# A bidirectional state-space block on 8 cores: partition halves hold two heads of one sequence instead of two sequences

### What does this kernel compute?

```python
def _ssd(xh, dt, A, Bm, Cm):
    cum = jnp.cumsum(dt * A, axis=1)
    diff = cum[:, :, None, :] - cum[:, None, :, :]
    decay = jnp.where(mask[None, :, :, None], jnp.exp(diff), 0.0)
    scores = jnp.einsum('bln,bsn->bls', Cm, Bm)[..., None] * decay * dt[:, None, :, :]
    return jnp.einsum('blsh,bshp->blhp', scores, xh)

def _mamba2(x, Win, Wconv, bconv, dt_bias, A_log, D, gn_w, Wout):   # x is rmsnorm'd; 8 heads of 16
    zxbcdt = x @ Win
    z = zxbcdt[..., :DIN]                                            # DIN = 128
    xBC = jax.nn.silu(_causal_conv(zxbcdt[..., DIN:DIN + CONVDIM], Wconv, bconv))
    xh, Bm, Cm = ...                                                 # 128, 16 and 16 columns of xBC
    dt = jax.nn.softplus(zxbcdt[..., -NHEADS:] + dt_bias)
    y = _ssd(xh, dt, A, Bm, Cm) + rev(_ssd(rev(xh), rev(dt), A, rev(Bm), rev(Cm)))
    y = y + D[None, None, :, None] * xh
    y = _rmsnorm(y.reshape(b, l, DIN) * jax.nn.silu(z), gn_w)
    return y @ Wout
```

### Which lines change?

The partition halves of the decay exponents, the scores and x now hold two heads (hh = 0, 1) of the same sequence; the sequence b is in the columns. z, the gated result, its squares and the output become one tile per sequence with all 128 channels, so the sums and the output projection are one 64-wide matmul for each sequence in place of two accumulating 128-wide ones, and the add that joined the squares is gone. The scores still come out with the sequences in the partition halves; VectorE writes each of them, scaled, to both halves, in four operations. In the own call four small DMAs per group do that. Decay and x matmuls are split in two by their output partitions. The decay rows are read from DRAM in one DMA instead of two.

```diff
-        GM = [SQ[:, 1024 + 512 * i:1536 + 512 * i] for i in range(2)]
+        GM = [sb(f"pair_scores{i}", 2 * BANK) for i in range(2)]
+        GM_OF_B = SQ[:, 1024:1536]
...
         def decay_rows(eng, g, k, name):
 
-            for b in range(NB):
-                rows = kept[NAMES.index(name), g].rearrange("j (h b x) n -> b (j h) (x n)", b=NB, x=2)[b]
-                eng.dma_start(LHS[k][g % 2][32 * k + 6:32 * k + 30, :].rearrange("p (u b l) -> p u b l", b=NB, l=L)[
-                    :, :, b, :], rows.rearrange("p (u l) -> p u l", l=L)).then_inc(sg(f"{PARTS_OF[k]}{g % 2}"), 16)
-
-        def decay_cols(eng, g, k, name, halves=range(NB), done=None):
-
-            for b in halves:
-                at = 32 * k + 3 * b
-                cols = kept[NAMES.index(name), g].rearrange("j (h b x) n -> b j h (x n)", b=NB, x=2)[b]
-                eng.dma_start(RHS[k][g % 2][at:at + 3, :].rearrange("j (h n) -> j h n", h=8), cols).then_inc(
+            rows = kept[NAMES.index(name), g].rearrange("j (r x) n -> (j r) (x n)", x=4)
+            eng.dma_start(LHS[k][g % 2][32 * k + 6:32 * k + 30, :], rows).then_inc(sg(f"{PARTS_OF[k]}{g % 2}"), 16)
+
+        def decay_cols(eng, g, k, name, heads=range(2), done=None):
+
+            for hh in heads:
+                at = 32 * k + 3 * hh
+                cols = kept[NAMES.index(name), g].rearrange("j (t h) n -> h j t n", h=2)[hh]
+                eng.dma_start(RHS[k][g % 2][at:at + 3, :].rearrange("j (t n) -> j t n", t=16), cols).then_inc(
                     sg(done or f"{PARTS_OF[k]}{g % 2}"), 16)
 
-        def own_cols(eng, g, k, halves=range(NB), done=None):
-
-            for b in halves:
-                at = 32 * k + 3 * b
-                cols = kept_own[k, :, g].rearrange("j (h b x) n -> b j h (x n)", b=NB, x=2)[b]
-                place = RHS[k][g % 2][at:at + 3, :].rearrange("j (h n) -> j h n", h=8)[:, :, 0:128]
-                eng.dma_start(place, cols).then_inc(
-                    sg(done or f"{PARTS_OF[k]}{g % 2}"), 16)
+        def own_cols(eng, g, k, heads=range(2), done=None):
+
+            for hh in heads:
+                at = 32 * k + 3 * hh
+                for x_ in range(2):
+                    cols = kept_own[k, :, g].rearrange("j (r x h) n -> x h j r n", x=2, h=2)[x_, hh]
+                    place = RHS[k][g % 2][at:at + 3, :].rearrange("j (r n) -> j r n", r=8)[:, :, 64 * x_:64 * x_ + 64]
+                    eng.dma_start(place, cols).then_inc(sg(done or f"{PARTS_OF[k]}{g % 2}"), 16)
+
...
+        def pair_rows(t, u, hh):
+
+            at = 512 * (u // 4) + 256 * hh + L * (u % 4)
+            return t[:, at:at + L]
+
+        def by_sequence(t):
+
+            return t.rearrange("p (b h l) -> p b h l", b=NB, l=L)
+
+        def scores_of(u):
+
+            a = L * (u % 8)
+            return GM[u // 8 % 2].rearrange("p (b n) -> p b n", b=NB)[:, :, a:a + L].unsqueeze(2).broadcast_to([128, NB, 4, L])
 
...
+                def spread_scores(g):
+
+                    if c != OWN_CALL:
+                        return
+                    sp.wait_ge(sg("gm_ready"), c * NGROUP + g + 1)
+                    for b in range(NB):
+                        for hh in range(2):
+                            place = own_gm[64 * hh:64 * hh + 64, :].rearrange("p (u b l) -> p u b l", b=NB, l=16)[
+                                :, 8 * g:8 * g + 8, b, :]
+                            scores = GM_OF_B[64 * b:64 * b + 64, 128 * g:128 * g + 128].rearrange("p (u l) -> p u l", l=16)
+                            sp.dma_start(place, scores).then_inc(sg(f"gm_spread{g % 2}"), 16)
+
                 rows_of_x(0)
+                if groups > 1:
+                    rows_of_x(1)
                 keep_decays(sp, "M", c)
                 sp.wait_ge(sg("decay_frames"), 128)
                 sp.wait_ge(sg("stored_M"), (c + 1) * 48)
...
-                    mm(bank[z_banks[i]], W(f"wz{i % 2}"), xn_group(i // 2), start=True, stop=True).then_inc(
-                        sg("z_psum"), 1)
+                    at = 64 * (i % 2)
+                    mm(bank[z_banks[i]], W("wz")[at:at + 64, :], xn_group(i // 2)[at:at + 64], start=True, stop=True,
+                       tile_position=(at, 0), skip_group_check=True).then_inc(sg("z_psum"), 1)
...
                         for at, w in ((3, wxa), (1, wxb)):
                             for b in range(NB):
-                                last = mm(bank[3][64 * b:64 * b + 64, 128 * j:128 * j + 128],
-                                          XS[(k // 2) % 2][b][:, PADL * q + at:PADL * q + at + L], w, start=False,
-                                          stop=(at == 1), tile_position=(0, 64 * b), skip_group_check=True)
+                                for hh in range(2):
+                                    h, to = slice(64 * hh, 64 * hh + 64), 128 * j + 64 * b
+                                    last = mm(bank[3][h, to:to + 64],
+                                              XS[(k // 2) % 2][b][:, PADL * q + at:PADL * q + at + L], w[:, h],
+                                              start=False, stop=(at == 1), tile_position=(0, 64 * hh),
+                                              skip_group_check=True)
...
                     cols = RHS[k][r].rearrange("p (h n) -> p h n", h=8)[:, :, a:a + L]
-                    return mm(bank[u % 3], LHS[k][r][:, 2 * a:2 * a + 128], cols, start=(k == 0), stop=(k == 1),
-                              skip_group_check=True)
+                    for hh in range(2):
+                        last = mm(bank[u % 3][64 * hh:64 * hh + 64, :], pair_rows(LHS[k][r], u % 8, hh), cols, start=(k == 0),
+                                  stop=(k == 1), tile_position=(0, 64 * hh), skip_group_check=True)
+                    return last
...
-                    for hd in range(2):
+                    for b in range(NB):
                         for by, first_ in ((Dhalf, True), (MM[u % 3], False))[skip_in:]:
                             for h4 in range(4):
-                                h = 4 * hd + h4
-                                a = 256 * hd + 64 * j
+                                r = 4 * b + h4
+                                a = 256 * b + 64 * j
                                 last = mm(bank[4 + k % 2][32 * h4:32 * h4 + 32, a:a + 64],
-                                          xs[:, 32 * h:32 * h + 32], by[:, 64 * h:64 * h + 64],
+                                          xs[:, 32 * r:32 * r + 32], by[:, 64 * r:64 * r + 64],
                                           start=first_ or skip_in, stop=not first_, tile_position=(0, 32 * h4),
                                           skip_group_check=True)
                     last.then_inc(sg("y_psum"), 1)
 
+                def of_sequence(out_, b, weights, tokens):
+
+                    return mm(out_[64 * b:64 * b + 64, :], weights, tokens, start=True, stop=True,
+                              tile_position=(0, 64 * b), skip_group_check=True)
+
                 def sum_squares(g):
 
-                    joined = g < groups - 2
-                    if joined:
-                        pe.wait_ge(sg("squares_joined"), past("squares_joined", c) + g + 1)
+                    pe.wait_ge(sg("gated_squared"), past("gated_squared", c) + g + 1)
+                    if g < groups - 2:
                         pe.wait_ge(sg("z_ready"), past("z_ready", c) + 2 * g + 4)
                         if g >= 1:
                             pe.wait_ge(sg("scaled"), past("scaled", c) + g)
                     else:
-                        pe.wait_ge(sg("gated_squared"), past("gated_squared", c) + g + 1)
                         pe.wait_ge(sg("gm_ready"), c * NGROUP + groups)
-                    for hd in range(1 if joined else 2):
-                        last = mm(bank[sum_bank(g, groups)], C("ssum"), squares[g % 2][hd], start=(hd == 0),
-                                  stop=(joined or hd == 1))
+                    for b in range(NB):
+                        last = of_sequence(bank[sum_bank(g, groups)], b, C("ssum")[:, 0:64], squares[g % 2][b])
                     last.then_inc(sg("squares_psum"), 1)
 
                 def project_out(g):
@@ -982,9 +1033,8 @@
                     else:
                         pe.wait_ge(sg("x_ready"), c * 2 * NGROUP + 2 * groups)
                     pe.wait_ge(sg("gated"), past("gated", c) + 2 * g + 2)
-                    for hd in range(2):
-                        last = mm(bank[out_bank(g, groups)], wog[hd], Z2[:, TOK * hd + BANK * g:TOK * hd + BANK * g + BANK],
-                                  start=(hd == 0), stop=(hd == 1))
+                    for b in range(NB):
+                        last = of_sequence(bank[out_bank(g, groups)], b, wog, Z2[:, TOK * b + BANK * g:TOK * b + BANK * g + BANK])
                     last.then_inc(sg("out_psum"), 1)
 
                 def sum_half(half):
@@ -993,9 +1043,9 @@
                     pe.wait_ge(sg("half_squared"), past("half_squared", c) + half + 1)
```

(112 more changed lines are left out.)

67 lines of the change are left out of this document (34 added, 33 removed).

### What does the profiler show before the change?

The page is one execution under the profiler, slowest core; times in us unless marked ns, Lnnn a source line. Parts: engine busy times, 40 slices in busy tenths (PEclk is TensorE's granted clock), DMA queues, the critical chain, the costliest instruction groups (busy, mean ns, idle before and its releaser), DMA issues.

```text
span 1117.7 us, 26106 instructions; the slowest of 8 cores (1107.7 to 1117.7 us)
## 1 busy us (share of the span) xinstructions
PE 876.7 (78%) x10458; PEld 444.8 (40%) x10458; DVE 822.8 (74%) x1281; ACT 743.7 (67%) x1286; POOL 575.1 (51%) x487
## 2 busy tenths in 40 slices
PE   2516676776675589989988998898799889987976
PEld 2302221222211245445544555454355545444643
DVE  2363999999996568766876787787678668765765
ACT  1027787788752658856875886787568768854455
POOL 0001777778887037726742872675167438703123
PEclk9997888889987689999999999999899999997999
DMA  8003544555551553025103402510250043015111
GB/s 267 0 1 48 61 59 65 70 75 76 69 73 18 179 105 65 3 62 107 30 6 96 95 5 54 113 33 3 67 112 18 29 95 75 3 52 105 27 24 30
DMA packets 115553, 69.13 MB, mean 62 GB/s; under 512 B 91161, under 2 KB 96065, under 8 KB 114408
## 3 DMA queue, kind: packets, MB, share of 16 engines
q1 hardware_dynamic: 110920, 64.10, 29.7%
q0 software_dynamic: 4512, 3.36, 1.3%
HBM read 22.62 MB, written 4.44 MB: 24 GB/s over the span
## 4 chain that ended last, share of the span: by engine, by line
PE 34%; DVE 17%; POOL 15%; ACT 14%; issue 13%; DMA 5%; SPq 1%; POOLq 0%; ACTq 0%; DVEq 0%
POOL Z L1594 11%; PE bank L870 8%; PE bank L904 5%; PE bank L956 3%; PE bank L884 3%; PE bank L986 2%; PE bank L974 2%; DMA decays_kept<-extra 2%; DMA SS<-decays_kept 1%; DVE O L2104 1%; ACT bank L1383 1%; PE bank L828 1%; PE bank L997 1%; DVE XP L1940 1%; ACT bank L1490 1%
## 5 line engine op out<-in xcount | busy, mean ns | idle before, releaser
L1874 DVE TENSOR_TENSOR_SCAN Z<-SS,bank 128x512 f32<-128x512 f32 x128 | 154.2, 1206 | 0.0
L1594 POOL TENSOR_TENSOR Z<-Z,folded_weights 128x512 f32<-128x512 f32 x96 | 127.3, 1332 | 48.9 <-DVE Z L1874 48.9
L870 PE MATMUL bank<-folded_weights,work 128*64 128x128 f32 x1856 | 135.2, 293 | 5.6 <-ACT bank L1383 3.3
L1320 ACT ACTIVATE SS<-extra,small 128x504 f32<-128x504 f32 x128 | 90.3, 714 | 52.3 <-DVE Z L1874 49.2
L870 PEld LDWEIGHTS bank<-folded_weights,work 128*64 128x64 f32 x1856 | 108.5, 145 | 36.5 <-issue 32.4
L1648 POOL TENSOR_TENSOR SQ<-SQ,folded_weights 128x512 f32<-128x512 f32 x68 | 85.8, 1271 | 69.8 <-DVE SQ L2215 68.8
L2031 DVE SCALAR_TENSOR_TENSOR work<-SQ,bank 64x512 f32<-64x512 f32 x116 | 79.5, 685 | 46.7 <-ACT SQ L1415 45.2
L1654 POOL TENSOR_TENSOR SQ<-O,SQ 128x512 f32<-128x512 f32 x74 | 97.0, 1314 | 23.6 <-ACT O L1499 22.4
L333 POOL DMA_DIRECT2D decays_kept<-extra x45 | 30.1, 674 | 133.7 <-ACT extra L1373 119.7
L956 PE MATMUL bank<-SQ,work 128*32 128x64 f32 x3200 | 94.0, 223 | 0.3
L756 PE MATMUL bank<-SS,channel_groups 128*128 128x512 f32 x128 | 77.8, 696 | 20.6 <-DVE Z L1874 18.5
(11 more groups left out here) (323 smaller groups left out, 2040.5 us busy)
## 6 DMA issues: line engine op xcount, KB each, us to landing
work<-XP SPq DMA_DIRECT2D x116, 134.0 KB, 2.5
extra<-SQ SPq DMA_DIRECT2D x32, 256.0 KB, 4.8
extra<-work SPq DMA_DIRECT2D x32, 256.0 KB, 5.2
Y<-Y SPq DMA_DIRECT2D x28, 256.0 KB, 4.1
block_weights<-callw SPq DMA_DIRECT2D x8, 735.0 KB, 4.4
decays_kept<-extra POOLq DMA_DIRECT2D x39, 64.0 KB, 3.0
work<-decays_kept SPq DMA_DIRECT2D x88, 24.0 KB
SS<-dec_rhs SPq DMA_DIRECT2D x2, 1024.0 KB, 6.9
```

The source lines that it names most:

```text
L870: last = mm(bank[3][64 * b:64 * b + 64, 128 * j:128 * j + 128], XS[(k // 2) % 2][b][:, PADL * q + at:PADL * q + at + L], w, start=False, s ...
L1320: A(dA[te % 3][:, :, 1:L], dt_wide[te // 2 % 4].rearrange("p (s l) -> p s l", l=L)[:, :, 1:L], ACT.Exp, scale=negA[:, te % S1:te % S1 + 1] ...
L1594: g.tensor_tensor(hc[t_ % 11], hs[t_ % 4], c_rep[k % 2][t_ % 2], ALU.mult).then_inc(sg("s1_hc"), 1)
L1874: v.tensor_tensor_scan(hs[t_ % 4], decay1[t_ % 3], weighed(t_), 0.0, ALU.mult, ALU.add).then_inc(sg("s1_h"), 1)
```

### What were the times without the change?

| | |
|---|---|
| median of 3 runs | 1120.09 us (1119.02 to 1122.71) |
| profiled execution, span of the slowest core | 1117.7 us (cores 1107.7 to 1117.7) |
| PE / PEld busy | 876.7 us (78%) / 444.8 us (40%), 10458 instructions each |
| DVE busy | 822.8 us (74%) |
| ACT busy | 743.7 us (67%) |
| POOL busy | 575.1 us (51%) |
| chain that ended last | PE 34%, DVE 17%, POOL 15%, ACT 14%, issue 13%, DMA 5% |
| DMA packets | 115553, of which 91161 under 512 B |
| DMA from issue to landing (work<-XP) | 2.5 us |
| weight loads of the x projection (L870, 128x64) | 1856 records, 108.5 us busy, 58 ns each |
| scaling of the scores, one 128x512 operation of DVE (L2058) | 0.683 us |
| granted TensorE clock, mean of the cores | 0.925 to 0.932 |

### What was predicted before the run?

TensorE was taken to set the pace mostly in block calls of about 94 us, each ending in one serial chain through it. Terms: -22 - 3 - 18 - 3 + 22 + 9 + 8 = -7, called -10: 1110 us, range 1088 to 1134.

### Did it help?

Change in run time: +1.1%.

The changed kernel takes 1133.68 us (median of 4 runs, 1132.51 to 1134.82) against 1120.93 us before; the ratio is 1.0112, 95% interval 1.0092 to 1.0132. It is slower by 12.8 us.

What follows compares the result with a forecast made beforehand.

Steps and rivals of the forecast that it cites:

- the own call's DMA: Own-rows call: scores go through a DMA landing after about 2.5 us, four times, 2 us counted each: 8 us added.
- the end of a call: Serial TensorE output projection, sum of squares, half sums and half outputs halve: 3.7 us a call, 22 in six, 3 in two short.
- the halved sums and projections: Two full-width matmuls become two 64-wide side by side: 22 and 3 us saved at call ends; projections inside calls also halve.
- the split matmuls: X projection with twice the records at half the columns, plus doubled decay matmuls: 9 us added in all.
- the score writes: VectorE scales scores in four 64x512 operations instead of one: 2.05 us per group, 3.5 us a call on the path, 22 us.
- the 18 inside the calls: Twice a call, VectorE's 1.65 us join disappears and a 1.9 us projection halves: at most 3.5 us a call, 18 us saved.
- the vanished join: VectorE's joining add, 1.65 us, on the chain twice a call, disappears; two of four groups lose it where score writes come.
- The decay rows: Fewer small packets for the decay rows: 3 us saved.

### Why was the prediction wrong: it priced the own call's DMA at its landing, and the end of a call at TensorE's busy time?

The forecast was 10 us faster, 1110 us; the kernel became 12.8 us slower, at 1133.7 us. That lies just within the range given (1088 to 1134), but on the other side. The forecast missed by 23 us: the term for the own call's DMAs was 11 us too low and the gain from the halved sums and projections some 23 us too high, while the split matmuls and the score writes, priced some 19 us too high together, offset a part of it.

**Main cause.** The own call, the seventh of eight, which computes a quarter of the rows, grew from 84.2 to 102.9 us. There the scaled scores are brought to both partition halves not by VectorE, as in the full calls, but by four small DMAs per group. With those DMAs replaced by four 64x128 copies of VectorE per group (0.22 us each) and nothing else altered, the changed kernel took 1115.0 us and the own call 86.7 us: 18.7 us of the kernel, more than the whole loss. Without that one choice the change would have been a gain of 0.6% (ratio to before 0.9937, interval 0.9918 to 0.9957).

**Why it costs 18 us and not 8.** The prediction counted 2 us for each of four groups, from a landing time of 2.5 us. The chain of waits in the own call shows the full round trip (start us, us, what; kernel after, core 7):

```profile
1069.02 1.03 DVE SQ L2180
1070.07 0.59 SPq L619
1070.70 0.62 SPq L619
1071.37 0.62 SPq L619
1072.03 2.06 DMA pair_scores<-SQ
1074.11 0.70 DVE SQ L2222
1074.82 0.07 issue
1074.89 1.71 POOL SQ L1675
1076.59 0.14 issue
1076.73 0.63 PE bank L1138 x27
```

The four DMAs of a group are issued one after another at 0.6 us each; the last of them lands 2.06 us later here, and 3.16 us later in a group on core 3. VectorE scales the scores and needs them in the same slot of its list, so nothing of this is hidden: from the end of the reduction to the multiplication passed 6.28, 6.26, 5.22 and 4.07 us in the four groups of core 3, where it was 1.68, 0.03, 0.03 and 0.03 us. That is 20.0 us more. Before the change the multiplication followed the reduction at once (core 3, last group):

```profile
1054.19 1.03 DVE SQ L2133
1055.24 0.70 DVE SQ L2175
```

With the same DMAs issued by GpSimd the shortest landing was 2.05 us. For a DMA issued by GpSimd, the Trainium skill's page "DMA: Bandwidth & Descriptors", section "Anatomy of one DMA — SWDGE (gpsimd) path", gives a fixed part of about 2.0 us, mostly until the target confirms the last byte; the trace agrees. The price of a round trip here, 4 to 7 us, was two to three times that. The queue was not the main cause: the same DMAs issued by GpSimd left the kernel at 1133.7 us and the waits at 22.6 us in sum; an issue took 0.68 us there and 0.62 us from the sync engine.

While TensorE waited, its clock fell too. Core 3 in the own call (stretch us, its length, busy us and instructions of PE, PEld, DVE, ACT and POOL, granted clock, DMA share, GB/s), before and then after:

```profile
1010.00:1066.00 56.00, 47.39 (x976) 34.35 (x977) 40.14 (x59) 26.77 (x50) 11.14 (x8) 0.92 0.28 57
```

```profile
1010.00:1066.00 56.00, 41.16 (x924) 28.57 (x924) 28.47 (x41) 19.54 (x36) 8.16 (x6) 0.78 0.30 54
```

The granted clock is 0.78 instead of 0.92, a mean between the two levels of 2.4 and 1.2 GHz (all cores: 0.78 to 0.85 instead of 0.85 to 0.94). In the 3.8 us after one of the waits it was 0.52, and a B and C projection took 3.38 us there, where the kernel before had done one in 1.74 us. How much of the 18 us is clock and how much is wait was not separated.

**The end of a call.** The prediction let four serial pieces of TensorE, two for the sums and two for the outputs, halve and so shorten each full call by 3.7 us. Right was that 64-wide tiles in two column groups run side by side: the two matmuls of a half output take 0.60 us instead of 1.03. Wrong was the size of the gain, and the traces show two reasons. Two of the four pieces stand ahead of the last matmuls with x and two behind them. The chain at the end of a call after the change (core 7; pieces under 0.1 us left out):

```profile
876.17 1.91 PE bank L1013 x4
878.08 0.31 PE bank L952 x2
878.39 0.58 PE bank L1005 x32
878.97 1.01 PE bank L1013 x4
879.98 1.52 PE bank L1005 x96
881.53 0.70 DVE Z L2119
882.25 0.29 ACT O L1595
882.55 0.42 DVE O L2131
882.99 0.43 DVE O L2131
883.43 0.44 DVE O L2131
883.93 1.62 POOL Y L1688
885.55 0.86 POOL Y L1716
886.54 0.69 DVE Y L2297
```

The first reason is the chain beside TensorE's. Behind the last matmuls with x (L1005) no matmul is left in it: VectorE's scaling of the output (L2131), GpSimd's two growth adds and a last add of VectorE end the call. Before the change the same adds stood beside TensorE's half sums and half outputs. The timeline of the kernel before (core 7) has GpSimd done at 888.30 us; VectorE's last add, behind its work on TensorE's last half, started at 888.98:

```profile
885.83 1.62 POOL L1638 TENSOR_TENSOR Y<-Y,O 128x512 f32<-128x512 f32 x1 [6.26 <-DVE O L2078]
887.39 0.91 POOL L1667 TENSOR_TENSOR Y<-Y,extra 128x256 f32<-128x256 f32 x1
888.98 0.68 DVE L2255 TENSOR_TENSOR Y<-Y,extra 128x256 f32<-128x256 f32 x1
```

GpSimd's adds were thus 0.7 us ahead, and about that much was won: from the last matmul with x to the next call it is 6.1 us instead of 6.7.

The second reason is the clock. The output projection at 876.17 us still takes 1.91 us, as long as at full width before, and the sum of squares right behind it 1.01. The stretch of the projection (core 7, columns as above):

```profile
876.00:878.00 2.00, 2.00 (x14) 0.48 (x6) 0.69 (x1) 1.98 (x3) 1.42 (x2) 0.50 0.00 0
```

Its granted clock is 0.50, the level of 1.2 GHz, where the projection before the change ran at 1.00; In both kernels TensorE had waited 1.7 us for VectorE just ahead of it; in the 16 us up to the end of that wait it was busy 13.0 us after the change and 14.1 before. Over all eight cores this projection ran at a lowered clock at 30 of the 48 ends of full calls, against 6 of 48 before, and took 1.51 us on average, where at full clock it takes 1.08. Over the six full calls the granted clock was 0.94 to 0.95, against 0.96 to 0.98 before. What this cost in all was not separated.

With the sums and projections issued twice, so that TensorE had its old stream time again, the changed kernel took 1146.6 us: 12.9 us in all for the halving, with what it does to the clock. The prediction had counted 25 us at the ends of calls alone (22 and 3), and of the 18 inside the calls some 11 for the projections, if each of two per call saves 0.95 us: about 36 in all.

**The score writes.** The prediction put 3.5 us per full call on the path, 22 us. Both runs that measured it confirm that VectorE's four 64x512 operations are on the path, at a price that depends on the rest: the same writes put into the kernel before cost 25 us (ratio 1.0225), and one operation of 128x512 in place of the four in calls 1 to 5 and 7 of the changed kernel, which leaves the other halves unwritten, gave back 10.3 us, 1.1 to 2.4 us per full call. The sum also used the vanished join twice, as a gain of its own and as the reason to put only 3.5 of the writes' 8.2 us per call on the path. A write of 64x512 took 0.687 us, as one of 128x512 had taken 0.683. The Trainium skill's page "VectorE: DVE Perf Modes", section "The TRN2 errata — SBUF-src ops pay a fixed extra latency per instruction", has the time of an fp32 add of two tensors as a function of the elements per partition alone, 691 ns for 512; the multiplications of this trace agree within 1%.

**The split matmuls.** Priced at 9 us; they cost nothing. The kernel before with only this splitting took 1115.9 and 1116.2 us against a median of 1121.4. Twice the records at half the columns took 37 ns in place of 71 ns each. The prediction's reading of its row was off as well: 256 records in 18.4 us are 1.15 us for 16, not 1.05, and so no less than it expected of 32 narrow ones.

**The decay rows.** Priced at a gain of 3 us for fewer packets. 10767 packets did go, and the stretch from the start of a call to its first matmul with x fell by 0.4 us a call on average, 2.5 us in six calls. That the DMA of the rows did it was not tested; the order of two other transfers changed with it.

**What stays open.** The full calls together are 2.5 us shorter. The halving is worth 9 us there, the writes cost about 12 (2 us per call, extended to call 0), the start gives 2.5; the rest, some 3 us, may be the join that is gone, which no run put back alone, or the splitting, with which alone the full calls of the kernel before took 599.2 us instead of 604.0. Why the writes cost 25 us in the kernel before and about 12 in the changed one, whether because the join has left VectorE or because TensorE has more slack, was not separated either. The lower clock lies in all these prices: with the sums and projections issued twice the late projection met it at 19 of 48 ends of calls, with the single score write at 37.

### What carries over to other kernels?

A piece that is busy on the path gives back only as much as the next chain beside it allows: before a gain is counted in full, follow what else must end before the same point. Look also at the granted clock of what is left: here a halved projection ran at a lowered clock at most ends of calls, and in places took as long as the full one. Look at every variant of a stage that a layout change touches, also the one that runs once; here one call of eight, priced at 8 us in one line of the sum, decided the sign. Where data must cross partitions inside one engine's ordered list, a few narrow operations of that engine (four at 0.22 us) beat a DMA, whose price is the issue of all pieces plus the landing, and which stands in full if the consumer follows in the same slot.

### What was not expected of the hardware?

Cutting every x matmul (128 moving columns into twice 64) and every decay matmul (128 stationary columns into twice 64 in two column groups) doubled the records and weight loads, and the kernel before did not become slower by it: the busy time of the x matmuls went from 109.0 to 114.0 us over six calls, the decay ones on SS from 74.6 to 77.5 us. The weight loads of 64 columns, busy 58 ns each while paced by the larger matmuls, took 34 ns each (103.6 us for 3072, core 3) once the matmuls were smaller; a busy time per record that overlaps a slower partner is no bound for the record itself:

```profile
L872 PEld LDWEIGHTS bank<-folded_weights,work 128*64 128x64 f32 x3072 | 103.6, 143 | 25.5 <-issue 20.9
```

In the kernel with less TensorE work the granted clock was lower, 0.94 to 0.95 over the full calls against 0.96 to 0.98 on the eight cores, and at 1.2 GHz the halved projection took the 1.98 us of the full one at 2.4 GHz.

Four DMAs of 64x128 values cost the same 4 to 7 us round trip whether the sync engine or GpSimd issued them.
